# Second mixture of experts from quarter 1 on: second products with the weights standing still and 512 token columns moving

**Trace summary.** The page is one execution under the profiler, slowest core; times in us unless marked ns, Lnnn a source line. Parts: engine busy times, 40 slices in busy tenths (PEclk is TensorE's granted clock), DMA queues, the critical chain, the costliest instruction groups (busy, mean ns, idle before and its releaser), DMA issues.

```text
span 1158.3 us, 22537 instructions
## 1 busy us (share of the span) xinstructions
PE 1076.7 (93%) x7970; PEld 915.9 (79%) x7970; DVE 770.6 (67%) x2293; ACT 652.7 (56%) x1290; POOL 438.0 (38%) x479
## 2 busy tenths in 40 slices
PE   4899999995699999999999999999998789999996
PEld 3677777774699999998778878877887679999996
DVE  3777777772355545464788888888888765655544
ACT  3677777781234343554667667766775335354532
POOL 4455555552240331050563464465345251202000
PEclk9899999998699999999999999999999899999999
DMA  3200000001210000000000002000000020000000
GB/s 87 73 2 0 0 0 0 0 1 37 64 46 1 1 1 29 1 28 1 1 1 29 1 1 64 1 1 1 1 28 2 1 64 19 1 10 1 10 1 19
DMA packets 23641, 18.36 MB, mean 16 GB/s; under 512 B 3416, under 2 KB 22400, under 8 KB 23552
## 3 DMA queue, kind: packets, MB, share of 16 engines
q1 hardware_dynamic: 23552, 17.19, 5.0%
HBM read 16.13 MB, written 1.05 MB: 15 GB/s over the span
## 4 chain that ended last, share of the span: by engine, by line
PE 56%; DVE 8%; ACT 7%; issue 4%; POOL 1%; POOLq 0%; DVEq 0%; ACTq 0%
PE ps L598 18%; PE ps L588 5%; PE ps L590 5%; PE ps L589 5%; PE ps L1288 3%; PE ps L756 3%; PE ps L1289 3%; PE ps L1290 3%; DVE m_M L1495 2%; PE ps L1337 2%; PE ps L1264 2%; PE ps L1241 1%; ACT m_xn L1422 1%; ACT L1440 1%; ACT L1412 1%
## 5 line engine op out<-in xcount | busy, mean ns | idle before, releaser
L702 DVE SCALAR_TENSOR_TENSOR tokens_a<-ps,gates,tokens_a 128x128 f32<-128x128 f32 x512 | 144.1, 344 | 198.3 <-PE ps L598 197.7
L300 POOL TENSOR_TENSOR probs<-probs,rden 128x1024 f32<-128x1024 f32 x64 | 121.2, 1894 | 112.7 <-DVE rden L277 112.7
L458 POOL TENSOR_TENSOR norm<-norm,neg_half 128x4 f32<-128x4 f32 x28 | 28.5, 1016 | 314.4 <-DVE norm L454 314.4
L628 ACT ACTIVATE tokens_b<-ps,cols 128x512 f32<-128x512 f32 x128 | 81.0, 683 | 116.6 <-PE ps L590 116.5
L628 ACT ACTIVATE f_hidden<-ps,cols 128x512 f32<-128x512 f32 x128 | 80.9, 683 | 109.1 <-PE ps L590 109.0
L598 PEld LDWEIGHTS ps<-W,f_hidden 128*128 128x128 f32 x1024 | 123.8, 191 | 9.3 <-ACT f_hidden L628 4.4
L598 PEld LDWEIGHTS ps<-W,tokens_b 128*128 128x128 f32 x1024 | 124.1, 192 | 5.1
L598 PE MATMUL ps<-W,f_hidden 128*128 128x128 f32 x1024 | 124.5, 275 | 3.6 <-DVE tokens_a L702 3.6
L598 PE MATMUL ps<-W,tokens_b 128*128 128x128 f32 x1024 | 124.7, 275 | 0.0
L226 ACT ACTIVATE probs<-ps,nm 128x256 f32<-128x256 f32 x256 | 118.1, 481 | 9.3 <-DVE nm L267 9.2
L588 PE MATMUL ps<-high,W1h 128*128 128x512 f32 x256 | 112.4, 439 | 0.0
(11 more groups left out here) (246 smaller groups left out, 2505.9 us busy)
## 6 DMA issues: line engine op xcount, KB each, us to landing
W<-in_L_ffn_w_dram SPq DMA_DIRECT2D x64, 128.0 KB, 2.3
m_cw<-in_L_attn_conv_w_dram SPq DMA_DIRECT2D x4, 768.0 KB, 3.9
in_all<-in_L_attn_in_w_dram SPq DMA_DIRECT2D x1, 1288.0 KB, 7.8
x_all<-in_L_attn_X_dram SPq DMA_DIRECT2D x4, 256.0 KB, 3.9
out_dram<-x_all SPq DMA_DIRECT2D x3, 256.0 KB, 2.3
probs<-in_L_attn_Wq_dram SPq DMA_DIRECT2D x1, 512.0 KB, 5.0
Wpost<-in_L_attn_Wpost_dram SPq DMA_DIRECT2D x4, 128.0 KB, 5.1
out_all<-in_L_attn_out_w_dram SPq DMA_DIRECT2D x1, 512.0 KB, 9.3
```

What stands on the lines that cost most here:

```text
L300: g.tensor_tensor(slot, slot, rden[:, j1 % 4, :].rearrange("p (w o) -> p w o", o=1).broadcast_to([P, W, 256]), ALU.mult).then_inc(s["n_rea ...
L628: last = a.activation(self.hidden[:, k % 2, h, :], self.H[:, (k + self.flip) % 2, h, :], self.func, bias=self.bias_of(n, h))
L702: last = v.scalar_tensor_tensor(out=acc[:, t, :], in0=self.Y[:, j % 2, t * P:(t + 1) * P], scalar=self.gates(of)[:, t, gate:gate + 1], in1 ...
```

**Timings so far.**

| what | value |
|---|---|
| time, median of 3 runs | 1160.95 us (1160.7 to 1162.14) |
| the profiled execution's own time; its span | 1160.02 us; 1158.3 us |
| 980 to 1140 us of the span, in each 20 us: PE busy; granted clock | 20.00 us; 1.00 |
| the same stretch: DVE busy; ACT busy, of each 20 us | 7.8 to 13.2; 7.5 to 12.3 us |
| a quarter, from one Silu of unit to the same of the next quarter (1000.58 to 1055.65 us) | 55.07 us |
| six first products of a unit, first start to last end (1002.08 to 1003.70 us) | 1.62 us |
| VectorE, statistics of a quarter (1017.47 to 1018.94 us) | 1.5 us |
| VectorE, normalising a quarter, 4 operations (1020.58 us) | 1.11 us |
| VectorE, selection of the best two (1031.43 to 1033.20 us) | 1.8 us |
| ScalarE, two copies of the transposed tokens (1023.21 to 1024.66 us) | 1.45 us |
| ScalarE, load, exponential, load (1029.89 to 1032.71 us) | 2.8 us |

**Reference program.**

```python
res = x
n = layer_norm(x, g1, be1)
x = res + n + (n @ mix_w + mix_b)
res = x
n = layer_norm(x, g2, be2)
probs = softmax(flat(n) @ router_w)                     # E = 8 experts
topw, topi = top_k(probs, 2)
combine = sum(one_hot(topi, 8) * topw[..., None], axis=1)
h = silu(einsum('td,edf->tef', flat, w1) + b1)           # every expert, F = 512
y = einsum('tef,efd->ted', h, w2) + b2
out = res + sum_e(combine[:, e] * y[:, e])
```

**Change tried.** Units k = 16 to 59 (quarters 1 to 3, less the last four units) take another way through the second product. Silu is written back into H; ScalarE copies H to SBUF as its fp32r high part, and VectorE subtracts that from H to give the low part, each into one of three buffers. TensorE keeps W2 (split by GpSimd into high and low parts during quarter 0 and the first steps of quarter 1) stationary and moves 512 tokens: six matmuls for a unit, and the two units of an expert gather in one bank. The result is transposed, hidden model column by token, so a gate is no longer a scalar of a partition: VectorE multiplies the bank by a tile with the gates of that expert in every partition, which SyncE makes with a DMA of the gates to memory and a broadcast back. GpSimd adds the product into the quarter's sum. At steps 35, 51 and 63 four transposes turn that sum back, and VectorE adds the residual. H of step k is free for step k+2 once the low part of k is taken. The work for the next quarter is moved two steps earlier from the mixing product on.

```diff
+class WideExperts(Experts):
...
+    def wide(self, k):
+        return 16 <= k < 60
+    def gates_out(self, sp, q, scratch):
+        mem = self.mem
+        sp.wait_ge(self.gT_sb, q + self.turn + 1)
+        sp.dma_start(scratch[q - 1], mem.gatesT[0:8, :]).then_inc(self.g_out, 16)
+        sp.wait_ge(self.g_out, 16 * q)
+        for e in range(8 if q < 3 else 6):
+            c = 8 * (q - 1) + e
+            wait(sp, self.gated_sb, c - 3)
+            sp.dma_start(mem.gate_rows[:, c % 4, :], scratch[q - 1, e:e + 1, :].broadcast_to([P, 512])).then_inc(self.g_in[c % 4], 16)
+    def split_out(self, g, n):
+        mem = self.mem
+        g.tensor_copy(mem.W2h[:, n, :, :], mem.W2[:, n, :, :]).then_inc(self.w2_split, 1)
+        g.wait_ge(self.w2_split, 2 * n + 1)
+        g.tensor_tensor(mem.W2l[:, n, :, :], mem.W2[:, n, :, :], mem.W2h[:, n, :, :].bitcast(F32),
+                        ALU.subtract).then_inc(self.w2_split, 1)
+    def pe_step(self, pe, q, n):
+        mem, k = self.mem, q * self.UNITS + n
+        if q < self.QUARTERS:
+            if q == 0:
+                pe.wait_ge(self.w_split, 2 * (n + 4 * self.turn) + 2)
+            if n == 0:
+                pe.wait_ge(self.low_sb, q + self.turn + 1)
+            wait(pe, self.h_sb, k - 1 + self.units)
+            if self.wide(k - 2):
+                pe.wait_ge(self.lo_done, k - 2 - 16 + 1)
+            for h in range(2):
+                half, out = slice(h * P, (h + 1) * P), self.H[:, (k + self.flip) % 2, h, :]
+                pe.matmul(out, mem.W1h[:, n, half], mem.xh[:, q % 2, :], start=True, stop=False)
+                pe.matmul(out, mem.W1l[:, n, half], mem.xh[:, q % 2, :], start=False, stop=False)
+                last = pe.matmul(out, mem.W1h[:, n, half], mem.xl[:, q % 2, :], start=False, stop=True)
+            last.then_inc(self.h_mm, 1)
+        if self.wide(k - 2):
+            self.pe_wide(pe, k - 2)
+        if k in (35, 51, 63):
+            self.pe_sum_across(pe, k // 16 - (k != 63))
+        if k and not self.wide(k - 1):
+            self.pe_plain(pe, k - 1)
+    def pe_wide(self, pe, j):
+        mem, unit, i = self.mem, j % 16, j - 16
+        slot, c = i % 3, i // 2
+        z = self.Y[:, c % 2, :]
+        if i % 2 == 0:
+            pe.wait_ge(self.acc_done, 16 + self.units)
+            wait(pe, self.gated_sb, c - 1)
+        pe.wait_ge(self.lo_done, i + 1)
+        if j < 32:
+            pe.wait_ge(self.w2_split, 2 * unit + 2)
+        for h in range(2):
+            opens, closes = i % 2 == 0 and h == 0, i % 2 == 1 and h == 1
+            pe.matmul(z, mem.W2h[:, unit, h, :], mem.hh[:, slot, h, :], start=opens, stop=False)
+            pe.matmul(z, mem.W2l[:, unit, h, :], mem.hh[:, slot, h, :], start=False, stop=False)
+            last = pe.matmul(z, mem.W2h[:, unit, h, :], mem.hl[:, slot, h, :], start=False, stop=closes)
+        last.then_inc(self.z_mm, 1)
+    def pe_sum_across(self, pe, q):
+        pe.wait_ge(self.z_sb, min(8 * q, 22))
+        pe.wait_ge(self.logits_out, min(q + 2, 4) + self.turn)
+        pe.wait_ge(self.bias_sb, min(q + 2, 4))
+        for u in range(4):
+            last = pe.transpose(self.ps[:, 6, u * P:(u + 1) * P], mem_rows(self.mem.sumT, q)[:, u * P:(u + 1) * P], self.mem.ident[:])
+        last.then_inc(self.zT_mm, 1)
...
+    def pe_plain(self, pe, j):
+        mem, unit = self.mem, j % 16
+        pe.wait_ge(self.h_sb, j + 1 + self.units)
+        if j < 16:
+            wait(pe, self.acc_done, j - 1 + self.units)
+            bank, opens, closes = j % 2, True, True
+        else:
+            bank, opens, closes = 0 if j < 62 else 1, j % 2 == 0, j % 2 == 1
+            if opens:
+                pe.wait_ge(self.gated_sb, 21 if j < 62 else 22)
+        for t in range(4):
+            for h in range(2):
+                last = pe.matmul(self.Y[:, bank, t * P:(t + 1) * P], self.hidden[:, j % 2, h, t * P:(t + 1) * P],
+                                 mem.W2[:, unit, h, :], start=opens and t == 0 and h == 0, stop=closes and t == 3 and h == 1)
+        last.then_inc(self.y_mm, 1)
+    def act_step(self, a, q, n):
+        mem, k = self.mem, q * self.UNITS + n
+        a.wait_ge(self.h_mm, k + 1 + self.units)
+        H, wide, i = self.H[:, (k + self.flip) % 2, :, :], self.wide(k), k - 16
+        if not wide:
+            wait(a, self.y_mm, (k - 1 if k < 16 else k - 45) + self.units)
+        for h in range(2):
+            last = a.activation(H[:, h, :] if wide else self.hidden[:, k % 2, h, :], H[:, h, :], self.func, bias=self.bias_of(n, h))
+        last.then_inc(self.h_sb, 1)
+        if wide:
+            a.wait_ge(self.h_sb, k + 1 + self.units)
+            if i == 0:
+                a.wait_ge(self.w2_split, 24)
+                a.wait_ge(self.y_mm, 15 + self.units)
+            wait(a, self.z_mm, i - 2)
+            a.copy(mem.hh[:, i % 3, :, :], H).then_inc(self.hi_done, 1)
+    def act_gates(self, a, q):
+        if q > 1:
+            a.wait_ge(self.g_out, 16 * (q - 1))
+        super().act_gates(a, q)
+    def vector_step(self, v, q, n):
+        mem, k = self.mem, q * self.UNITS + n
+        if 1 <= k <= 16:
+            self.vector_sum(v, k - 1)
+        if self.wide(k - 2) and k % 2 == 1:
+            self.vector_gate(v, (k - 18) // 2)
+        if k == 63:
+            self.vector_open(v, 3)
+            self.vector_sum(v, 61)
+        if k == 64:
+            self.vector_sum(v, 63)
+        if self.wide(k):
+            i = k - 16
+            v.wait_ge(self.hi_done, i + 1)
+            wait(v, self.z_mm, i - 2)
+            v.tensor_tensor(mem.hl[:, i % 3, :, :], self.H[:, (k + self.flip) % 2, :, :], mem.hh[:, i % 3, :, :].bitcast(F32),
+                            ALU.subtract).then_inc(self.lo_done, 1)
+    def vector_gate(self, v, c):
+        mem = self.mem
+        v.wait_ge(self.z_mm, 2 * c + 2)
+        v.wait_ge(self.g_in[c % 4], 16 * (c // 4 + 1))
+        wait(v, self.z_sb, c)
+        v.tensor_tensor(mem.gated, self.Y[:, c % 2, :], mem.gate_rows[:, c % 4, :], ALU.mult).then_inc(self.gated_sb, 1)
+    def pool_sum(self, g, c):
+        mem, total = self.mem, mem_rows(self.mem.sumT, 1 + c // 8)
+        g.wait_ge(self.gated_sb, c + 1)
+        g.wait_ge(self.bias_sb, 2 + c // 8)
+        wait(g, self.z_sb, c)
+        g.tensor_tensor(total, total, mem.gated, ALU.add).then_inc(self.z_sb, 1)
+    def vector_bias(self, v, q):
+        v.wait_ge(self.b_mm, q + self.turn + 1)
+        wait(v, self.zT_mm, q - 2)
+        v.tensor_copy(mem_rows(self.mem.sumT, q), self.ps[:, 6, :]).then_inc(self.bias_sb, 1)
+    def vector_sum(self, v, j):
+        q, unit, late = j // 16, j % 16, j >= 16
+        acc = self.quarter(self.acc, q)
+        v.wait_ge(self.y_mm, (j - 43 if late else j + 1) + self.units)
+        v.wait_ge(self.acc_ready, q + self.turn + 1)
+        wait(v, self.acc_done, (16 + (j - 61) // 2 if late else j) + self.units)
+        bank, gate = (0 if j < 62 else 1) if late else j % 2, unit // 2
+        for t in range(4):
+            last = v.scalar_tensor_tensor(out=acc[:, t, :], in0=self.Y[:, bank, t * P:(t + 1) * P],
+                                          scalar=self.gates(q)[:, t, gate:gate + 1], in1=acc[:, t, :],
+                                          op0=ALU.mult, op1=ALU.add)
+        last.then_inc(self.acc_done, 1)
+    def vector_open(self, v, q):
+        flat = [self.quarter(x, q).rearrange("p t d -> p (t d)") for x in (self.acc, self.rest)]
+        v.wait_ge(self.zT_mm, q)
+        v.tensor_tensor(flat[0], self.ps[:, 6, :], flat[1], ALU.add).then_inc(self.acc_ready, 1)
...
+            if s == 4 and q in (1, 2):
+                ex.vector_open(v, q)
...
+            if (q == 0 and n >= 2) or (q == 1 and n < 2):
+                if (q, n) == (0, 2):
+                    g.wait_ge(x_done, 32)
+                ex.split_out(g, 16 * q + n - 2)
+            if ex.wide(16 * q + n - 2) and n % 2 == 1:
+                ex.pool_sum(g, (16 * q + n - 18) // 2)
```

More of the change, by code:

```diff
@@ L725, in run, with __init__, pe_bias @@
         step(eng, Q, 0)
+class WideExperts(Experts):
+    def __init__(self, mem, *args, **named):
+        super().__init__(mem, "f", *args, **named)
+        self.w2_split, self.hi_done, self.lo_done, self.z_mm, self.gated_sb, self.z_sb, self.zT_mm, self.g_out, self.bias_sb = (
+            mem.sem("f_" + s) for s in ("w2_split", "hi", "lo", "z_mm", "gated", "z_sb", "zT_mm", "g_out", "bias_sb"))
+        self.g_in = [mem.sem(f"f_g_in{u}") for u in range(4)]
+    def wide(self, k):
[60 more added lines that the diff above has]
+        last.then_inc(self.zT_mm, 1)
+    def pe_bias(self, pe, q):
+        if q == 0:
+            return super().pe_bias(pe, q)
+        pe.wait_ge(self.gT_sb, q + self.turn + 1)
+        pe.wait_ge(self.logits_out, q + self.turn + 1)
+        pe.matmul(self.ps[:, 6, :], self.b2, self.mem.gatesT[0:8, :], start=True, stop=True).then_inc(self.b_mm, 1)
+    def pe_plain(self, pe, j):
[82 more added lines that the diff above has]
```

(90 more changed lines are left out.)

**Forecast.** TensorE was taken to set the pace where the change acts. Some 16 us saved, less 11 for stalls, 1 at the entry and 0.7, was given as about 4 us less: 1156.5 us predicted, range 1146 to 1165.

**Outcome.** Change in run time: +1.1%.

The changed kernel took 1173.88 us (median of 4 runs, 1172.45 to 1175.07) against 1161.08 us before; the ratio is 1.0108, 95% interval 1.0091 to 1.0126. It is 12.8 us slower, where about 4 us less was forecast. With the experiments the kernel before was run again, 19 times, with a median of 1160.32 us; the ratios of the experiments refer to that.

A forecast was written before the change was run, and what follows sets the result against it.

The forecast's parts named there:

- TensorE's own saving: Split second products: unit falls from 3.16 to about 2.76 us, 17.6 us removed over 44 units, some 16 after transposes.
- 3.5 was forecast: Quarter 3, with almost none of the next quarter's work: 12 x 0.40 - 1.3 = 3.5 us of gain stays.
- The loss in quarters 1 and 2: Next-quarter work on VectorE and ScalarE stalls TensorE by 5.5 us in each quarter, leaving next to no gain there.
- whatever else VectorE or ScalarE does in its queue beyond its gap stalls TensorE: Two H buffers: their chain takes 5.3 us per two units against TensorE's 5.52, so extra queue work stalls TensorE.
- GpSimd has room: Side claim that GpSimd can take its added work; no size given.
- 16 - 11 - 1 - 0.7: Saving 16 us, less 11 for quarters 1 and 2, 1 at the entry and 0.7 not itemised: about 4 us less.
- The strongest way to the other side: Subtraction or hand-overs 0.3 us longer, two-unit loop above 5.52 us everywhere, all stalls grow: about 1168 us; slower overall 0.19.

**Why the prediction was wrong.**

**The main cause.** About 4 us less was forecast, and the kernel became 12.8 us slower, because TensorE stood in its own queue at transposes for the next quarter's tokens and gates, whose input VectorE had not made. In quarters 1 and 2 these waits took 16.9 us (for 7.9 us of them the products behind the transposes lacked their input too), and the halved clock behind the longer of them 6.8 us more, while TensorE's own work shrank by some 12 to 13 us. With the same new products and each transpose moved to two steps behind its input, those waits were zero, the clock stayed up and the kernel took 1150.99 us instead of 1173.88 us. With the preparation merely put back to where it had stood, it took 1160.46 us, against 1160.32 us for the kernel before. By quarters the loss is 4.6 us in quarter 0 and 11.8 us in quarters 1 and 2, and quarter 3 gave back 3.4 us.

**TensorE's own saving: right.** Six products of 512 columns were to take 1.38 us and a unit 2.76 us; units follow 2.72 us apart. A quarter less its waits takes about 49 us, and the last quarter, which prepares nothing, gained 3.4 us where 3.5 was forecast.

**The loss in quarters 1 and 2: right in kind, but only one of two ways was priced.** The step that failed was "whatever else VectorE or ScalarE does in its queue beyond its gap stalls TensorE", priced at 5.5 us a quarter. It followed only the delay that returns through the subtraction and the two buffers of hidden values. That way is real. In the changed kernel 1.1 us of it stand in the open, and 7.9 us more are the part of the waits at the transposes in which the low part for the next first products was missing too: 9.0 us in two quarters, where 11 was forecast. With the transposes two steps behind their input it came out alone, with 6.6 us. The other way, TensorE waiting for the results of that other work, wasn't priced at all: it held TensorE for the remaining 9.0 of the 16.9 us, and the clock fell behind it.

**Why these results came late.** The change places the first of the transposes one step behind the VectorE work that feeds them, where it was three. The two others were one step behind before as well, and there TensorE waited 0.2 us in all; now they take 12.5 of the 16.9 us. A step is 0.4 us shorter, a chain of Silu, copy and subtraction stands ahead of that work in VectorE's queue, and two statistics fall into one step. With the first transposes back at three steps, their waits were gone and the two others still waited 8.3 us. How much each of these brings wasn't taken apart.

**The clock: not foreseen.** The granted clock before was 1.00 throughout these quarters, and the sum took that as given. A stalled TensorE did not keep it. The Trainium skill, on the page "TensorE: Matmul & The Clock Gate", section "What's actually happening", has the array pass either half or all of the clock's pulses according to how busy it has lately been. The trace agrees, with three products in 1.28 us behind a wait of 2.85 us and 0.67 us otherwise.

**Quarter 0: left out.** The sum began at the 44 changed units, but quarter 0, whose products are the old ones, became 4.6 us longer. Two things in it changed, and either alone suffices. With only the earlier steps in the old kernel it became 3.3 us longer: a wait of 3.6 us at the first transposes, where one of 1.8 us had been, and a stretch at the lower clock. With the new kernel's preparation at its old steps, so that GpSimd's splitting of the second weights is what is new there, it became 4.1 us longer: TensorE's wait for VectorE's sum behind the normalising for two norms grew from 1.8 to 3.0 us, and behind it the granted clock was 0.50 from 950 to 955 us. So most of it is the clock, set off by a wait only 1.2 us longer:

```profile
949.99 3.75 PE L824 MATMUL ps<-W,f_hidden 128*128 128x128 f32 x16 [3.00 <-DVE tokens_a L895]
```

"GpSimd has room" was true of GpSimd's time but not of what it does to its neighbour. The normalising began 0.6 us later, behind GpSimd's part of the norm, and its second four operations, beside the splits, took 2.36 us where they had taken 1.75 beside fewer of them and take 1.11 alone; the first four took 2.36 us in both kernels. With the splits as they were and the transposes two steps behind their input the waits here were 1.0 and 1.4 us, the clock stayed at 1.00, and the quarter took 59.63 us against 60.55 before (its step for the bias, about 1 us, had moved out of it). Splitting those weights elsewhere wasn't tried.

**The sum itself.** Its terms, 16 - 11 - 1 - 0.7, give 3.3 us, not about 4, and the forecast of 1156.5 us lies 4.5 us below the time before; against 12.8 us to the other side that is small.

**The strongest way to the other side** named a loop of more than 5.52 us for two units and 1168 us. The loop was short enough, the subtraction being 1.22 us and two undisturbed units 5.44 us; the time ended on that side by another way.

**What to carry to other kernels.**

When a step of a software pipeline gets shorter, or an engine's main work comes later within it, recount for every in-order queue how far each consumer stands behind its producer; a distance of one step, which cost nothing at 3.16 us a step, no longer held here, and two steps did. Price stalls in both directions: the delay that an engine's extra work puts on the main chain, and the wait of the main engine for that extra work's result. Engine totals don't show the second, and it is the cheaper one to mend, since only positions in queues change. And when a view of waits names one releaser, look at what stands next in the queue: it may have been late as well, and then mending the first gives back only the difference.

**What the runs showed of the hardware.**

- TensorE's clock fell to 1.2 GHz behind waits of 2.8 and 3.4 us in the changed kernel (0.66 over the 5 us from 1083 us on). It stayed at 2.4 GHz behind a wait of 2.0 us there (1.00 from 1068 to 1071.5 us). In the kernel with the preparation put back it stayed there from 980 to 1120 us, with waits of up to 2.7 us, and fell to 0.50 (950 to 955 us) behind one of 3.0 us.
- A tiny VectorE operation took as long as the GpSimd addition that had started just before it. The timeline of the changed kernel, GpSimd and then VectorE:

```profile
1095.34 1.29 POOL L1202 TENSOR_TENSOR x_all<-x_all,tokens_a 128x512 f32<-128x512 f32 x1 [4.86 <-DVE tokens_a L463]
```

```profile
1095.39 1.29 DVE L670 TENSOR_TENSOR r_equal<-r_logits,best 128x32 f32<-128x32 f32 x1
1096.71 0.19 DVE L671 TENSOR_REDUCE r_small<-r_above 128x4 f32<-128x32 f32 x1
```

  The same comparison took 0.19 us in the kernel before, where that addition ran at another time. It stands in the chain that makes the gates, for which TensorE then waits 3.4 us. The page "SBUF — State Buffer" of the Trainium skill, section "SBUF: two separate sides", has the two engines share a pair of ports that one holds for a whole instruction; the trace agrees, with 1.29 us for 0.19 us.
